# The context rows of two attentions held in another order in DRAM

## What was changed

The host lays the context rows out as [sample, 125 partitions, 12 rows, 128] in place of [sample, 1500 rows, 128], so that the twelve rows which one SBUF partition holds (rows p, 125 + p, 250 + p, ...) stand side by side in DRAM. Both attentions then load each partition as one run of 6144 bytes in place of twelve runs of 512 bytes. The tile in SBUF, its content, the bytes, the order of the issues and all semaphores stay as they were.

```diff
--- before.py
+++ after.py
@@ -2993,7 +2993,7 @@
         norm("n0")
         with ExitStack() as kept:
             held = ExpertWeights(nc, kept, ctx, "e0", 128, 3, 352, a["L0_ffn_w1"], a["L0_ffn_w3"], a["L0_ffn_w2"], None)
-            sigmoid_attention(ph, xT, xnT, a["ctxT"], a["ctx"].rearrange("b (t p) d -> b p t d", p=KT),
+            sigmoid_attention(ph, xT, xnT, a["ctxT"], a["ctx"],
                               a["mask"], a["L0_xattn_WqT"], col("L0_xattn_bq"), a["L0_xattn_Wk"], col("L0_xattn_bk"), ident,
                               psum, ahead=held.loads())
             held.pairs(kept)
@@ -3030,7 +3030,7 @@
                                 for n, to in zip(names, weights)])
                     folded_weights(ph, weights, weights_in, a["L2_xattn_gate"].rearrange("(o d) -> o d", o=1), bo[1],
                                    w_in, w_out, psum)
-                key_softmax_attention(ph, "a2", xnT, a["ctxT"], a["ctx"].rearrange("b (t p) d -> b p t d", p=KT),
+                key_softmax_attention(ph, "a2", xnT, a["ctxT"], a["ctx"],
                                       qx2_d, ox_d, w_in, None, 64.0 ** -0.5, ident, ones, None, psum)
             output_projection(ph, "o2", xT, ox_d, w_out, bo[1], psum)
         norm("n5")
@@ -3081,7 +3081,8 @@
     i = {n: np.asarray(x) for n, x in inputs.items()}
 
     a = {
-        "xT": i["x"].reshape(T, D).T, "ctx": i["ctx_1024"], "ctxT": i["ctx_1024"].transpose(0, 2, 1),
+        "xT": i["x"].reshape(T, D).T, "ctx": i["ctx_1024"].reshape(B, NT, KT, D).transpose(0, 2, 1, 3),
+        "ctxT": i["ctx_1024"].transpose(0, 2, 1),
         "mask": i["mask_BxS2_ik1"].reshape(B, NT, KT).transpose(2, 0, 1),
         "ident": np.eye(D, dtype=np.float32),
```

## What the kernel has to compute

```python
# x (32, 56, 128), ctx_1024 (32, 1500, 128), mask_BxS2_ik1 (32, 1500)
x = x + _L0_xattn_ref(_layernorm(x, axis=-1), ctx_1024, ctx_1024, mask_BxS2_ik1, L0_xattn_Wq, L0_xattn_bq, L0_xattn_Wk, L0_xattn_bk)
...
x = x + _L2_xattn_ref(_layernorm(x, axis=-1), ctx_1024, L2_xattn_ln_gamma, ...)
...
def _L0_xattn_ref(Q, K, V, K_mask, Wq, bq, Wk, bk):
    import jax, jax.numpy as jnp
    import numpy as np
    import math
    INPUT_SIZE = 128
    DK = INPUT_SIZE // 2
    Qp = jnp.einsum('bqd,ed->bqe', Q, Wq) + bq
    Kp = jnp.einsum('bkd,ed->bke', K, Wk) + bk
    scores = jnp.einsum('bqe,bke->bqk', Qp, Kp) / math.sqrt(INPUT_SIZE)
    scores = jnp.where((K_mask == 1)[:, None, :], -jnp.inf, scores)
    alpha = jax.nn.sigmoid(scores)
    matched_seq = jnp.einsum('bqk,bkv->bqv', alpha, V)
    return matched_seq

def _L2_xattn_ref(x, context, ...):
    xn = _layernorm(x, ln_gamma, ln_beta)
    q = (xn @ w_q).reshape(B, SQ, NUM_HEADS, DIM_HEAD)
    kv = context @ w_kv
    k, v = jnp.split(kv, 2, axis=-1)
    ...
    scores = jnp.einsum('bqhd,bkhd->bhqk', q * SCALE, k)
    attn = jax.nn.softmax(scores, axis=-1)
    out = jnp.einsum('bhqk,bkhd->bqhd', attn, v).reshape(B, SQ, INNER)
    out = out @ w_out + b_out
    return out * jnp.tanh(gate[0])
```

## Where the time went without the edit

| | before |
|---|---|
| median of 3 runs | 4190.12 us (4185.22 to 4194.77) |
| profiled execution, its own time | 4192.19 us |
| its span in the trace | 4190.3 us |
| mean granted TensorE clock | 0.937 |
| TensorE busy | 3734.1 us (89%) |
| VectorE busy | 2728.3 us (65%) |
| ScalarE busy | 2271.2 us (54%) |
| DMA queue of SyncE | 211582 packets, 323.73 MB, 26.3% of 16 engines |

### One profiled run, no edit

One profiled execution on the slowest core, in us unless ns is written; L12 is line 12 of the kernel. 1 busy time (PEld: TensorE's weight loads), 2 busy tenths in 40 slices (PEclk: granted clock), 3 DMA queues, 4 the chain that ended last, 5 costly groups with the idle time before them and its releaser, 6 DMA issues. The chain is left out here.

```text
span 4190.3 us, 102801 instructions
## 1 busy us (share of the span) xinstructions
PE 3734.1 (89%) x35756; PEld 2596.3 (62%) x35756; DVE 2728.3 (65%) x5149; ACT 2271.2 (54%) x4737; POOL 1566.2 (37%) x1063
## 2 busy tenths in 40 slices
PE   6776669999999587899999999999869999999868
PEld 3554546666666365588888888888525555555546
DVE  2111528888888743688888888888266667777653
ACT  2112337777777343466666666666235666666623
POOL 0001527777777442232333332332022333333234
PEclk9888889999999798899999999999978999999979
DMA  4444133333333112522112111211322222222302
GB/s 123 138 140 129 49 94 100 94 91 99 96 89 92 61 31 53 194 68 71 59 63 70 66 65 56 70 66 37 150 56 73 69 78 73 73 73 73 103 25 57
DMA packets 224026, 342.39 MB, mean 82 GB/s; under 512 B 26207, under 2 KB 157020, under 8 KB 223102
## 3 DMA queue, kind: packets, MB, share of 16 engines
q1 hardware_dynamic: 211582, 323.73, 26.3%
q0 software_dynamic: 6720, 13.78, 1.3%
q10 hardware_dynamic: 5568, 2.75, 0.3%
HBM read 210.11 MB, written 40.83 MB: 60 GB/s over the span
## 5 line engine op out<-in xcount | busy, mean ns | idle before, releaser
L1274 ACT ACTIVATE a_pThi<-psum 125x512 f16<-125x512 f32 x672 | 380.6, 601 | 430.9 <-PE psum L1155 430.9
L1840 DVE TENSOR_REDUCE a_tops<-psum 112x2 f32<-112x1000 f32 x384 | 444.0, 1195 | 173.5 <-PE psum L1607 173.5
L1376 DVE TENSOR_REDUCE a_tops<-psum 128x1 f32<-128x500 f32 x672 | 435.9, 678 | 100.1 <-PE psum L1142 100.1
L935 DVE TENSOR_REDUCE a_ntop<-psum 125x16 bf16<-125x896 f32 x384 | 417.2, 1086 | 127.0 <-PE psum L745 120.3
L880 POOL TENSOR_TENSOR a_f<-a_p 125x896 f32<-125x896 f32 x192 | 400.6, 2086 | 212.9 <-ACT a_p L824 212.5
L1173 PE MATMUL psum<-a_vhi,a_pThi 125*128 125x128 f16 x2688 | 474.1, 219 | 0.4 <-DVE a_a L1357 0.4
L1173 PE MATMUL psum<-a_vhi,a_pTlo 125*128 125x128 f16 x2688 | 472.6, 219 | 0.0
L1173 PE MATMUL psum<-a_vlo,a_pThi 125*128 125x128 f16 x2688 | 472.2, 219 | 0.0
L1736 ACT ACTIVATE a_p<-psum 125x448 f32<-125x448 f32 x768 | 375.7, 541 | 164.1 <-PE psum L1644 159.5
L1142 PE MATMUL psum<-a_cThi,a_qx 128*128 128x500 f16 x1344 | 431.8, 376 | 18.5 <-issue 14.8
L824 ACT ACTIVATE a_p<-psum 125x448 f32<-125x448 f32 x768 | 375.5, 541 | 122.2 <-PE psum L753 117.6
(11 more groups left out here) (368 smaller groups left out, 8124.9 us busy)
## 6 DMA issues: line engine op xcount, KB each, us to landing
a_ctxT<-in_ctxT SPq DMA_DIRECT2D x96, 750.0 KB, 4.4
a_ks<-a_khi SPq DMA_DIRECT2D x512, 93.8 KB, 2.1
a_ks<-a_klo SPq DMA_DIRECT2D x384, 93.8 KB, 2.1
sa_ctxT<-in_ctxT SPq DMA_DIRECT2D x32, 750.0 KB, 15.3
sa_cx<-in_ctx SPq DMA_DIRECT2D x32, 750.0 KB
a_cx<-in_ctx SPq DMA_DIRECT2D x32, 750.0 KB
qx_scratch<-a_stage SPq DMA_DIRECT2D x4, 3584.0 KB, 10.8
a_qx<-qx_scratch SPq DMA_DIRECT2D x32, 448.0 KB, 3.4
```

The lines of the kernel that those rows point to most:

```text
L935: nc.vector.tensor_reduce(ntop[s % 2][:].rearrange("p (a h) -> p a h", a=2), psum[0:KT, 2 * (s % 2):2 * (s % 2) + 2, 0:HALF].rearrange("p ...
L1274: nc.scalar.activation(pT[s % 2][0][:, 4 * i:4 * i + 4, :].rearrange("p t n -> p (t n)"), psum[0:KT, T_BANK + i, :], ACT.Copy).then_inc(hi ...
L1376: nc.vector.tensor_reduce(tops[:, s, m:m + 1], psum[:, m, 0:500], AX.X, ALU.max).then_inc(tops_done, 1)
L1840: nc.vector.tensor_reduce(tops[0:QTOP, 2 * half:2 * half + 2, i, m], psum[0:QTOP, pair_at(n):pair_at(n) + 2, 0:500], AX.X, ALU.max).then_i ...
```

## Expected

The prediction took five DMA engines' loads to bound the sigmoid attention: 10.8 - 9.5 = 1.3 us a sample, times 31 = 40 us, plus about 2 us at the later attention's start, giving 4148 us (4115 to 4178).

## Measured

Faster: a run takes 1.2% less time than it did.

| | before | after |
|---|---|---|
| median | 4187.67 us (4172.2 to 4194.77, 4 runs) | 4137.06 us (4128.32 to 4141.57, 4 runs) |
| span of the profiled execution | 4190.3 us | 4126.5 us |
| ratio | 1 | 0.9882 (95%: 0.9854 to 0.991) |
| packets of all queues | 224026 | 136026 |

What follows compares the result with a forecast made beforehand.

Steps and rivals of the forecast that it cites:

- the loads and not TensorE set the pace: Sigmoid attention: row loads are issued every 10.8 us, while undisturbed TensorE samples stand 7.17 us apart, so loads set the period.
- five engines carry the load whatever the piece size: Sigmoid attention's row load: 125 partitions divide into five equal shares, so five engines carry it, 107 GB/s, also with larger pieces.
- larger pieces would not make the transfer faster: Sigmoid attention's row load: five engines already at full rate (21 GB/s each), so 768 KB still takes 7.2 us.
- the held issue leaves a gap, and that this gap goes: Sigmoid attention: transposed load's 9.87 us issue delays the next row load; freeing it saves 1.3 us times 31, 40 us.
- 2 us come where the later attention starts: Start of the later attention: about 2 us saved; otherwise TensorE bounds it and its loads land early.
- the 6 KB pieces might move slower or hold back the transposed load: Rival, sigmoid attention: at 19 GB/s an engine, period 10.6 us and, with a lost gap, 4195 us; no separate chance given.

## Afterwards

### Why the prediction of the time held, and why its step on the piece size failed

The main cause of the outcome: in the sigmoid attention the pace is set by the load of the context rows, whose 125 partitions are carried by five of the 16 DMA engines. Larger pieces made each of these five engines faster, from 111 to 131 GB/s together, and SyncE's next issue was no longer held. The period of a sample fell from 10.7 to 8.5 us and the kernel's time from 4187.67 to 4137.06 us (ratio 0.9882, 0.9854 to 0.991). Measured apart, the faster pieces were worth about 39 us and the free issue 19 us (31 and 25 us by the start of the last output matmul in single profiled executions): the pieces are the larger part either way.

**That the loads and not TensorE set the pace: right.** With three rows of padding to each group of 125, so that the row load covers 128 partitions and all 16 engines, the period was 7.1 us, TensorE's own, with 512-byte pieces (4076.32 us) as with 6144-byte ones (4079.42 us). TensorE's windows of 100 to 200 us in the sigmoid attention (columns: length, busy time and count of TensorE, of its weight loads, of VectorE, ScalarE and GpSimd, then granted clock, DMA share and GB/s), before:

```profile
100.00:200.00 100.00, 73.75 (x388) 51.38 (x387) 11.20 (x37) 17.48 (x19) 0.00 (x0) 0.90 0.48 145
```

after:

```profile
100.00:200.00 100.00, 86.86 (x513) 58.19 (x511) 14.43 (x47) 19.83 (x23) 0.00 (x0) 0.99 0.54 176
```

and with 512-byte pieces on 128 partitions:

```profile
100.00:200.00 100.00, 100.00 (x601) 66.76 (x600) 17.07 (x56) 24.65 (x28) 0.00 (x0) 1.00 0.71 216
```

TensorE's 73.75 us of 100 become 86.86 and then 100.00. The granted clock was 0.90, 0.99 and 1.00. Before, behind an idle stretch of 2.1 us, the 24 output matmuls took 4.49 us at a granted clock of 0.62 (213.55 to 218.04 us), between the levels of 2.4 and 1.2 GHz; in an undisturbed sample they took 2.83 us at 1.00. These slow matmuls did not set the pace there: they ended at 218.04 us, and the next row load left only at 221.42 us, behind the held issue. What the clock alone was worth was not tried.

**That five engines carry the load whatever the piece size: right.** The prediction read this from the plateau of 107 GB/s at 35.4% of 16 engines and from 125 dividing into five equal shares. In a clean stretch after the change the load took 31.1% of 16 engines, 4.98. The Trainium skill, "DMA: Bandwidth & Descriptors", section "Why a DMA increments its semaphore by 16 and not by 1", has the number of engines as the largest one up to 16 that divides the slowest dimension; the two padded runs agree, 128 partitions landing in 5.0 us from issue and 125 taking 6.9 us for their data alone.

**That larger pieces would not make the transfer faster: wrong.** This is the step that failed. The prediction took the five engines to be at full rate, 21 GB/s each, with 512-byte pieces, and so had the faster pieces at nothing. The row beside it seemed to bear this out: with the transposed load under way, 257 GB/s at 83.5% of 16 engines, 19 GB/s an engine. But there both loads were under way at once. Where the transposed load was alone, its 6000-byte pieces moved at 420 GB/s at 100.7% of 16 engines, 26.2 GB/s each, in the trace of before: the full rate could have been read there. In clean stretches of the later attention, with five engines drawing, 512-byte pieces gave 22.2 GB/s an engine and 6144-byte pieces 26.2. With the transposed load on ScalarE's queue and the row load on SyncE's, 6144-byte pieces took 4132.5 us and 512-byte pieces 4171.25 us: 38.8 us, the larger part of the gain, from a term that the prediction had at zero. The intervals of the two ratios to before (0.984 to 0.9873, and 0.994 to 0.9969) lie well apart. The granted clock differed as well (0.98 against 0.89 from 100 to 300 us); that the five engines had no idle stretch with the small pieces speaks against TensorE's slower matmuls as the pace. A second arrangement, the row load in halves on two queues, gave 41.6 us (4165.72 and 4124.08 us) with 3072-byte pieces. The Trainium skill, "DMA: Bandwidth & Descriptors", section "Why small descriptors are slow (HBM only)", charges about three cycles per packet on top of one per 32 bytes: by that, an estimate, 512-byte pieces reach 16/19 and 6144-byte ones 192/195 of the full rate, a ratio of 0.86. The traces agree with 111/131 = 0.85.

**That the held issue leaves a gap, and that this gap goes: right in kind, too large in size.** SyncE's transposed load took a median of 9.25 us to issue before and 0.35 us after. While it was held, the rate fell to 23 to 51 GB/s for about 2 us in each period. The prediction priced the gap at 1.3 us a sample, 40 us (its parts add up to 9.4 us a sample, and its last sum takes 9.5; with 9.4 it would be 43 us). With the transposed load on ScalarE's queue and the pieces left at 512 bytes, the period fell from 10.7 to 9.9 us, 0.8 us a sample, in the profiled executions, and the kernel by 19 us (ratio 0.9954, 0.994 to 0.9969), 0.6 us a sample. While the gap lasted, one or two of the five engines were still at work. The rest of what the prediction took for a gap was no gap. Both loads together put 153.6 + 48 = 201.6 KB on each of the five engines; over a period of 9.9 us that is 20.4 GB/s, and over 8.5 us after the change 23.7 GB/s, each about nine tenths of the clean rate (22.2, 26.2). While both loads are under way at once, an engine is slower: from 203 to 204.5 us after the change it was 278 GB/s at 93.9% of 16 engines, 18.5 GB/s each. Why is not shown.

**The two misses offset each other, and that is luck.** 40 us for the gap, 2 us for the later attention and nothing for the pieces were forecast; 19 us for the gap and about 39 us for the pieces were measured apart. Their sum, 58 us, is within the interval of the change's own gain (38 to 61 us by the ratio).

**That 2 us come where the later attention starts: wrong.** The wait of GpSimd for the first rows there went from 2.4 to 1.8 us. That attention runs from its first to its last split of the rows in 2898.4 - 1701.3 = 1197.1 us before and 2837.9 - 1640.1 = 1197.8 us after (GpSimd's splits, before and then after):

```profile
L1096 POOL TENSOR_TENSOR a_vhi<-a_cx,ones x32: 3432/3440/3449, 1701.3 to 2898.4; 125x1536 f16<-125x1536 f32 x32
...
L1096 POOL TENSOR_TENSOR a_vhi<-a_cx,ones x32: 3437/3442/3451, 1640.1 to 2837.9; 125x1536 f16<-125x1536 f32 x32
```

The loads do not bound it: GpSimd's splits waited for TensorE 30 times and for a row load once, and the last row load was issued at 2847.5 us and first read at 2898.4 us. In the profiled pair the sigmoid attention ended 66.9 us sooner, this attention began 61.2 us sooner: some 6 us were given back in the stages between them. About 3.6 of them lie right behind the sigmoid attention: the router's ScalarE instruction on `r_prob` started 32.4 us after the last output's copy before and 36.0 us after. The rest was not followed.

**That the 6 KB pieces might move slower or hold back the transposed load: it did not happen.** An engine moved 26.2 GB/s with them, not 19, and the transposed load landed sooner (11.7 in place of 15.3 us).

### What to carry to other kernels

Count the engines that a load uses before its pieces: a rate that stays level at a small and steady share of 16 engines (31.1% for five) was the sign of few engines here, and 125 partitions in place of 128 cost this kernel 114 us (4190.0 against 4076.32 us), more than twice what the layout gave. Where few engines were the limit, the piece size did count (15% less at 512 bytes), and so did the number of pieces, since with 300 of them on each engine the next issue of the same sequencer was held. Take the full rate of an engine from a stretch in which one load alone is under way: with two at once the same trace gave 19 GB/s in place of 26.

### What the runs showed of the hardware that was not expected

- An engine of five that drew for one load alone moved 26.2 GB/s with 6144-byte pieces and 22.2 GB/s with 512-byte pieces, and one of 16 that drew for one load alone, with 6000-byte pieces, 26.2 GB/s (420 GB/s). With both loads under way it was 19 GB/s before (257 / (0.835 x 16)) and 18.5 after.
- Behind loads of 1500 pieces on five engines the next issue on the same queue was held longer from sample to sample: in the first samples the next transposed load was issued in 0.34 us, then in 2.14, 4.72, 7.36 and 9.25 us. With 125 pieces these issues took 0.36 us at most. What holds them is not seen in the traces.
- Moving the other load to another sequencer's queue did not empty the first queue: the row load's own issue was then held, for up to 10.2 us, at no visible cost: the rate of that stretch shows no time at which the five engines were out of pieces.
